# Layer 0's causal mask: a select on POOL behind the exponential in place of a PE pass ahead of it

### What does this kernel compute?

```python
itilde = einsum('bsd,hd->bhs', gate_in, Wi_w) + Wi_b[None, :, None]
ftilde = einsum('bsd,hd->bhs', gate_in, Wf_w) + Wf_b[None, :, None]
csum = cumsum(log_sigmoid(ftilde), axis=-1)
Fmat = csum[..., :, None] - csum[..., None, :]
F_act = where(tril(ones((seq, seq))), Fmat, -inf)
Dtilde = F_act + itilde[..., None, :]
max_d = max(Dtilde, axis=-1, keepdims=True)
D = exp(Dtilde - max_d)
Ctilde = einsum('bhid,bhjd->bhij', qh, kh) * D / TAU
maxit = maximum(abs(sum(Ctilde, axis=-1, keepdims=True)), exp(-max_d))
Htilde = einsum('bhij,bhjd->bhid', Ctilde, vh) / (maxit + 1e-06)
# then a norm of each head, the residual, and a top-2 mixture of 8 experts
```

### Which lines change?

The PE pass that adds the mask (0 or -1e30) to the bank is gone. POOL instead selects on the exponential's buffer behind ACT, putting 0 where the mask is, and the multiply on DVE waits for the select. In POOL's program the select of step U stands first in its step.

```diff
+        e_cut = sig("e_cut", SLOTS)
...
+            def causal_cut(U):
+                pool.wait_ge(e_exp.sem, e_exp.at(0, U + 1))
+                gp.affine_select(out=ex[U % 3], in_=ex[U % 3], compare_op=ALU.is_ge, fill=0.0, base=0,
+                                 pattern=[[0, 4], [1, P]], channel_multiplier=-1).then_inc(e_cut.sem, 1)
...
             for t in range(-2, NG + 4):
                 for k in range(SLOTS):
+                    U = SLOTS * t + k
                     f, n, p, q, r = t + 1, t + 2, t - 1, t - 2, t - 3
+                    if 0 <= U < SLOTS * NG:
+                        causal_cut(U)
                     if 0 <= q < NG and k == 0:
                         residual0(q)
                     if k >= 1 and 0 <= r < NG:
                         send(r, k - 1)
...
             def weigh(U):
                 dve.wait_ge(s_done.sem, s_done.at(0, U + 1))
-                dve.wait_ge(e_exp.sem, e_exp.at(0, U + 1))
+                dve.wait_ge(e_cut.sem, e_cut.at(0, U + 1))
...
                 pe.wait_ge(e_exp.sem, e_exp.at(0, U - 1))
-                pe.matmul(bank[:, :], ident_bf[:], causal[:, :].unsqueeze(1).to_broadcast([P, 4, P]),
-                          start=True, stop=True)
                 pe.matmul(bank[:, :], a_row[g % 2][part, :], v_wide[g % 2][part, 4 * hf:4 * hf + 4, :].rearrange("p h i -> p (h i)"),
-                          start=False, stop=True, skip_group_check=True).then_inc(d_done.sem, 1)
+                          start=True, stop=True).then_inc(d_done.sem, 1)
```

### What does the profiler show before the change?

One profiled execution on the slowest core, in us unless ns is written; L12 is line 12 of the kernel. 1 busy time (PEld: TensorE's weight loads), 2 busy tenths in 40 slices (PEclk: granted clock), 3 DMA queues, 4 the chain that ended last, 5 costly groups with the idle time before them and its releaser, 6 DMA issues.

```text
span 1045.5 us, 16959 instructions
## 1 busy us (share of the span) xinstructions
PE 890.3 (85%) x5322; PEld 669.7 (64%) x5322; DVE 664.3 (64%) x1629; ACT 585.7 (56%) x1868; POOL 481.4 (46%) x521
## 2 busy tenths in 40 slices
PE   4999888885141999998999999999999999999965
PEld 3444444432131888886778777887778877788752
DVE  4456677685340656664778767777677776777740
ACT  3556543542121666664656666766667666676642
POOL 4224555755543434562455626556265562643230
PEclk9658656575555999998999999999999999999995
DMA  7402334031102555651000001010010100100000
GB/s 217 160 11 102 117 117 184 22 109 50 41 23 69 157 166 173 181 167 67 16 14 13 9 4 39 1 34 8 3 39 2 33 9 3 29 2 11 1 11 11
DMA packets 58408, 63.33 MB, mean 61 GB/s; under 512 B 8128, under 2 KB 37840, under 8 KB 58320
## 3 DMA queue, kind: packets, MB, share of 16 engines
q1 hardware_dynamic: 54224, 53.86, 16.0%
q0 software_dynamic: 4096, 8.40, 2.7%
HBM read 31.04 MB, written 31.20 MB: 60 GB/s over the span
## 4 chain that ended last, share of the span: by engine, by line
PE 56%; issue 13%; POOL 13%; ACT 8%; DVE 7%; DMA 1%; SPq 0%; ACTq 0%; POOLq 0%; DVEq 0%
PE bank L1680 8%; PE bank L1343 8%; PE bank L1337 6%; PE bank L1339 6%; PE bank L1338 6%; POOL routed L525 4%; PE pair L1337 4%; PE pair L1339 4%; PE pair L1338 4%; ACT fzone L655 3%; ACT fzone L879 2%; PE bank L1432 2%; ACT rzone L872 2%; DVE rzone L1261 2%; PE pair L1444 2%
## 5 line engine op out<-in xcount | busy, mean ns | idle before, releaser
L601 POOL TENSOR_TENSOR fzone<-fzone 128x512 f32<-128x512 f32 x128 | 133.3, 1042 | 239.7 <-DVE fzone L1252 239.7
L1343 PE MATMUL bank<-ident,fzone 128*128 128x128 f32 x888 | 144.9, 289 | 96.6 <-ACT fzone L655 58.5
L879 ACT ACTIVATE fzone<-pair,fzone 128x128 f32<-128x128 f32 x512 | 181.0, 372 | 15.1 <-DVE fzone L1248 15.1
L1343 PEld LDWEIGHTS bank<-ident,fzone 128*128 128x128 f32 x888 | 109.8, 148 | 122.6 <-ACT fzone L655 62.4
L872 ACT ACTIVATE rzone<-bank 128x512 fp32r<-128x512 f32 x128 | 76.5, 598 | 143.1 <-PE bank L1339 143.1
L1680 PEld LDWEIGHTS bank<-fzone 128*128 128x128 f32 x1024 | 130.0, 191 | 18.6 <-issue 6.7
L1261 DVE TENSOR_TENSOR rzone<-bank,rzone 128x512 fp32r<-128x512 f32 x128 | 88.2, 689 | 82.1 <-ACT rzone L872 82.0
L1680 PE MATMUL bank<-fzone 128*128 128x128 f32 x1024 | 136.8, 276 | 1.0 <-DVE fzone L1257 1.0
L525 POOL DMA_INDIRECT routed<-fzone,idx x64 | 64.6, 1009 | 101.3 <-issue 97.1
L879 ACT ACTIVATION_READ_ACCUMULATOR fzone<-pair,fzone 128x1 f32 x512 | 108.6, 212 | 0.0
L1257 DVE COPY fzone<-bank 128x512 f32<-128x512 f32 x128 | 87.3, 682 | 22.1 <-PE bank L1343 21.4
(11 more groups left out here) (267 smaller groups left out, 1920.4 us busy)
## 6 DMA issues: line engine op xcount, KB each, us to landing
routed<-fzone SPq DMA_DIRECT2D x9, 2048.0 KB, 9.7
fzone<-in_L_ffn_w_dram SPq DMA_DIRECT2D x46, 256.0 KB, 3.0
fzone<-routed SPq DMA_DIRECT2D x23, 256.0 KB, 4.0
yout<-fzone SPq DMA_DIRECT2D x23, 256.0 KB, 4.2
fzone<-in_ctx_dram SPq DMA_DIRECT2D x16, 256.0 KB, 3.1
fzone<-in_x_dram SPq DMA_DIRECT2D x8, 256.0 KB, 3.5
out_dram<-fzone SPq DMA_DIRECT2D x8, 256.0 KB, 2.3
routed<-fzone,idx POOLq DMA_INDIRECT x64, 2.3
```

Source lines behind the costliest of these rows:

```text
L601: gp.tensor_tensor(pr[K % 3], pr[K % 3], pm[K % 4][:, 2, :].unsqueeze(2).to_broadcast([P, HQ, P]), ALU.mult).then_inc(p_ready.sem, 1)
L879: last = sc.activation(pr[K % 3][:, i, :], ABANK[K % 2][:, P * i:P * i + P], ACT.Exp, bias=m[:, 0, i:i + 1], accum_out=m[:, 1, i:i + 1])
L1343: last = pe.transpose(dst[:, P * b:P * b + P], src[:, b, :], ident[:])
```

### How fast was the old version?

| | |
|---|---|
| median of 3 runs | 1049.12 us (1045.4 to 1052.21) |
| profiled execution | 1047.6 us, span 1045.5 us |
| PE busy | 890.3 us (85%) |
| DVE busy | 664.3 us (64%) |
| ACT busy | 585.7 us (56%) |
| POOL busy | 481.4 us (46%) |
| weighting multiplies of layer 0 | 64, starts at 33.6 to 254.2 us |

### What was expected?

Where sends run, no engine is full: steps wait on a circle through POOL, ACT, PE and DVE. First 24 steps even, five groups at 3 to 5 us, 20 us in all, gave 1068 us, range 1048 to 1090.

### Faster or slower?

The kernel now needs 1.7% more time.

The changed kernel took 1065.78 us (median of 4 runs, 1064.14 to 1067.43) beside 1047.26 us of the kernel before; the ratio is 1.0173, 95% interval 1.0125 to 1.0221. The forecast was 1068 us.

What follows compares the result with a forecast made beforehand.

Steps and rivals of the forecast that it cites:

- The size is the smaller part: POOL, layer 0: 64 selects, 51 us in all, were called the smaller part; standing behind POOL's sends, the larger.
- DVE's idle time of 51.1 us for the exponential: DVE before its weighting multiply: idle 51.1 us, so anything put between exponential and multiply is felt.
- The multiply of step 3 moves from 178.11 to about 186, behind the held sends and the layer norm.: Group at 175 us: step 3's select follows held sends and layer norm, delaying the multiply and 3.7 us of DVE work.
- Sends wait for exponentials in turn: POOL, groups with sends: sends wait for exponentials; no separate size given.
- The first 24 steps were forecast even: Layer 0's steps without sends: exponential some 0.6 us earlier, the select takes it back, so they come out even.
- A select was put at about 0.8 us: POOL, each of 64 steps: a 128x512 select estimated at half of 1511 ns, about 0.8 us.
- The price of 3 to 5 us for each of five groups: Layer 0's five groups with sends: each 3 to 5 us longer, 20 us in all.
- The way to the other side: Selects all fit POOL's idle issue time, PE's relief gives 0.4 us in each of 24 steps: 1039 us; faster by over 1% 0.11.
- Nothing was won back later: After layer 0's groups: no loss is won back, since the experts start behind the last group.

Runs made afterwards that it cites:

- work without any wait: Against the changed kernel: full select on zeros nobody reads, POOL waiting for no exponential, multiply waiting for the exponential alone, mask left out; 1051.71 us.

### Why the total was right and the main reason was not

The forecast was 1068 us, some 20 us slower; measured were 1065.8 us against 1047.3, 18.5 us slower. The main cause is that POOL's in-order stream became longer and was held, and not that the multiply on DVE stands behind it. Counted from the kernel with neither pass nor select (1044.5 us), the select costs 21.3 us. With the full select on POOL, on zeros that nobody reads, behind the wait for each exponential, and with the multiply waiting for nothing new, the kernel took 1059.4 us: 14.9 of the 21.3 us are there. The larger part of them is the select's own time. With POOL waiting for each exponential but selecting nothing the kernel took 1047.8 us, so the wait is worth 3.3 us and the full select 11.6 us. With a select of 16 columns that the multiply waits for it took 1052.3 us, and with the full one 1065.8 us: 13.5 us. The start of POOL's residual sum of layer 0's last group, read from one trace of each, gives 9.4 us (283.29 to 292.71) and 9.8 us (287.55 to 297.33) for the same two steps. Both pairs cross sessions (runs on different occasions), in which the kernel before had medians of 1044.4 to 1047.3 us.

By the same mark, counted from the kernel before, the whole is: 3.7 us gained by the missing pass (281.57 to 277.91), 5.4 us lost by POOL's wait for the exponentials, 9.4 us by the select's time, 4.6 us by the multiply's wait for the select; together the 15.8 us between 281.57 and 297.33. By medians the last term is 6.3 us, but those two kernels ran in different sessions, and their ratios to the kernel before (1.0173 and 1.021) overlap in their intervals, so for the multiply's wait the two traces speak, with single executions. The kernel with the 16-column select against the one where POOL only waits agrees: the residual moved by 4.3 us (283.29 to 287.55) and the median by 4.5 us, with 14.2 us of short selects in it.

What these terms are worth in the groups with sends alone is less clear. These are steps 24 to 63; the first 24 of the 64 steps run without sends. By the time from the multiply of step 24 to that last residual sum the loss over the kernel with neither is 14.9 us: POOL's wait 5.0 us, the select's length 7.8 us if it is added before the multiply's wait and 4.8 us if after it, and the multiply's wait 2.2 or 5.1 us. The length is the largest term in one order and level with the others in the other. In the first 24 steps the length took back the 4.3 us that the missing pass gave.

Point by point:

- "The size is the smaller part", the larger being that the multiply stands behind POOL's sends. This step failed. The select's length is the largest single term of the whole (9.4 to 13.5 us), the multiply's wait is 4.3 to 6.3 us, and with the multiply set free of POOL the kernel still took 1059.4 us. I had read DVE's idle time of 51.1 us for the exponential as the sign of the limit; POOL's idle "issue" time between its sends looked like slack. Much of it was not: with neither pass nor select the chain of one group was 37.4% issue and 29.2% sends, nearly all of it POOL's own stream. In the changed kernel the chain holds the select for 14.6 us of the 190.1 us from step 24 to the last residual sum.
- "The multiply of step 3 moves from 178.11 to about 186, behind the held sends and the layer norm." The picture was right: in the changed kernel the multiply of that step ran at 191.93 us, right behind the bias of 191.02 and the select of 191.17, and the DVE work behind it moved along (2.3 us of it by the timeline of the kernel before, where the forecast said 3.7). It came 10.6 us after the first multiply of its group before, and 18.3 us after it in the changed kernel. Its weight was overrated: the group as a whole, to the first multiply of the next, became only 2.7 us longer (34.8 to 37.5 us), and over all groups the multiply's wait is some 4 to 6 us.
- "Sends wait for exponentials in turn" held. Alone it cost 3.3 us by median and 5.4 us by the last residual, and with the select moved one step ahead, so that POOL waits for the next exponential before it sends, the kernel took 1103.3 us.
- The first 24 steps were forecast even, and were: step 24 began at 107.26 us against 107.06. Without the select it began at 102.77 us, so the missing pass gave 4.3 us and the select took 4.5 us.
- A select was put at about 0.8 us and took 645 ns. The price of 3 to 5 us for each of five groups was close, if high: from the second to the seventh residual sum the changed kernel lost 15.1 us (106.20 to 272.98, against 105.47 to 257.18), 3.0 us a group.
- The way to the other side was that the selects fit into POOL's idle issue time. A part of them did: POOL's busy time rose by 38.9 us and the span by 16.6 us, and the 41.3 us of selects cost 9.4 to 13.5 us by the runs. The rest did not fit, as a part of that idle time is itself on the chain.
- Nothing was won back later: the last send began at 345.81 us against 328.71, 17.1 us later, and the spans differ by 16.6 us.

The forecast gave no sum of its two parts, only a price of 3 to 5 us a group for both. That price came near by some luck: the multiply's wait was taken as the larger part and the effect of the select's length as the smaller, and the two errors stand against each other. Two questions stay open. One is whether work and wait together cost more than each alone: by medians work without any wait cost 7.2 us, the wait alone 3.3 and both together 14.9, 4 us above the sum; by the last residual they cost 10.4, 5.4 and 14.8 us, which is 1 us below it, and the ten runs with work alone spread from 1047.6 to 1057.5 us. The other is how much of the select's cost reaches the time through DVE products that run beside it: DVE was busy for 11.8 us more when the select on zeros was put in (669.7 to 681.5), and for 4.1 us more with the full select in place of 16 columns (663.6 to 667.7).

### What carries over to other kernels?

Before giving work to an engine with a low busy share (POOL had 46%), look at the chain in the stage itself: idle issue time between an engine's DMA sends can be part of the longest chain. An in-order engine that serves two pipelines ties them together by each wait it is given, and each operation can lengthen both; here 9.4 to 13.5 of 41.3 us came through. To tell work, wait and being waited for apart, run the new operation on data that nobody reads, the wait without the operation, and the operation cut to a few columns. Each of these brings something of its own, here 222 ns for 16 columns and 11.8 us more of DVE's busy time beside the select on zeros, so read what else changed.

### What did the runs show of the hardware that was not expected?

Small operations on DVE took longer beside POOL's, and ended with them. In the changed kernel (timeline: start us, us):

```profile
165.43 2.50 DVE L1053 TENSOR_TENSOR fzone<-fzone 128x32 f32<-128x32 f32 x1
165.97 1.91 POOL L507 TENSOR_TENSOR rzone<-fzone 128x1024 fp32r<-128x1024 f32 x1
167.82 0.64 POOL L512 TENSOR_SCALAR_AFFINE_SELECT fzone<-fzone 128x512 f32<-128x512 f32 x1
167.97 0.54 DVE L1054 TENSOR_TENSOR fzone<-fzone 128x32 f32<-128x32 f32 x1
```

and in the kernel before, the same two on DVE:

```profile
195.13 1.91 POOL L506 TENSOR_TENSOR rzone<-fzone 128x1024 fp32r<-128x1024 f32 x1
195.50 1.59 DVE L1044 TENSOR_TENSOR fzone<-fzone 128x32 f32<-128x32 f32 x1
197.13 0.19 DVE L1045 TENSOR_TENSOR fzone<-fzone 128x32 f32<-128x32 f32 x1
```

The first product ended within 0.1 us of POOL's 1.91 us operation in both. The second took 0.19 us before and 0.54 us with the select beside it, and ended 0.05 us after the select. The Trainium skill, page "SBUF — State Buffer", section "Who interferes with whom", says that a DVE instruction with two SBUF inputs contends with a GpSimd instruction that reads SBUF. The trace agrees in the three products that took longer, by their ends. In the changed kernel the first product had begun 0.54 us ahead of POOL's operation by the record, and still ended with it. What these holds are worth in all was not measured; DVE's whole busy time rose by 3.4 us. But they do reach the chain: between step 24 and the last residual, the first of the two products has 5.1% of the chain in the changed kernel (9.7 us) and 3.1% in the kernel before (5.4 us).

The sends were held while large transfers ran. In the kernel before, SP starts two fills of 2048 KB at 167.72 us, and the core's DMA engines then move some 400 GB/s until about 180 us; POOL idles 6.58 and 4.20 us ahead of the sends of 175.02 and 182.12 us, against 1.77 us between the two sends of 188.15 and 190.90 us. That the transfers cause the hold was not tested.

The granted clock of TensorE and the matmuls' durations did not go together. The kernel with the select on zeros that POOL waits for, 60 to 275 us (busy time of the engines, then the granted clock), and one of its matmul groups; then the same of the kernel with neither:

```profile
60.00:275.00 215.00, 168.18 (x1076) 90.54 (x1076) 156.04 (x472) 99.34 (x269) 142.45 (x173) 1.00 0.25 87
...
L1444 PE MATMUL bank<-rzone 32*128 32x512 f32 x54 | 42.7, 790 | 0.8 <-issue 0.8
```

```profile
60.00:275.00 215.00, 167.99 (x1089) 91.89 (x1087) 148.45 (x505) 101.95 (x275) 111.57 (x127) 0.50 0.25 88
...
L1437 PE MATMUL bank<-rzone 32*128 32x512 f32 x53 | 41.9, 791 | 0.7 <-issue 0.7
```

The records say 1.00 (2.4 GHz) in one and 0.50 (1.2 GHz) in the other, and the same matmul took 790 and 791 ns. Two executions of the first kernel with a mean granted clock of 0.98 took 1060.45 and 1060.37 us, two with 0.83 took 1055.2 and 1058.52 us. So no part of the differences here is put down to the clock. What the record of the clock means here stays open.
